# Small-K projections of a ten-stage audio tower: three bf16 products on 128 rows become one fp32 product on 64

### What is the reference?

```python
h = L0_tok(x)                                     # 8 heads; 1536 tokens in three groups of 512
h = h + L0_attn(_layernorm(h), ...)               # "sparse": tanh, w_in, top 30% of tokens, scan
h = h + L0_ffn(_layernorm(h), ...)                # 4 experts + a shared MLP
h = h + L1_attn(_layernorm(h), ...)               # 8 heads of 8
h = h + L1_ffn(_layernorm(h), ...)                # 8 experts, gelu
h = h + L2_attn(_layernorm(h), ...)               # one head of 64
h = h + L2_ffn(_layernorm(h), ...)                # causal attention + 8 experts (silu(x w1) * (x w3)) w2
h = h + L3_attn(_layernorm(h), ...)               # one head of 64
h = h + L3_ffn(_layernorm(h), ...)                # 16 experts, 2 of them kept for each token

def L3_ffn(x, gate_w, gate_b, w1, b1, w2, b2, gamma, beta):
    topk_vals, topk_idx = jax.lax.top_k(x @ gate_w + gate_b, 2)
    topk_w = jax.nn.softmax(topk_vals, axis=-1)
    h = jax.nn.relu(jnp.einsum('bsh,ehf->bsef', x, w1) + b1)        # 64 -> 128 for each expert
    expert_out = jnp.einsum('bsef,efh->bseh', h, w2) + b2           # 128 -> 64
    sel = jnp.take_along_axis(expert_out, topk_idx[:, :, :, None], axis=2)
    y = x + jnp.sum(topk_w[..., None] * sel, axis=2)
    return (y - mean(y)) / jnp.sqrt(var(y) + 1e-5) * gamma + beta
```

### What does the change do?

Features and weights stay fp32. `normed_done` writes each token's 64 features twice side by side; four fp32 transposes then put the same features on rows 0 to 63 and 64 to 127 of `xt`. Each projection of 512 tokens is one fp32 matmul on one 64-row strip; two that follow each other use different strips and banks. Products with the tokens as the stationary operand (`values`, gates) are one fp32 matmul each on strip 0. The splitting of tokens on VectorE, ScalarE and GpSimd and that of weights at the start are gone, and ScalarE and VectorE each copy half of the turned tokens.

```diff
-        w_ab = sb("w_ab", [P, CHIP_N], BF16)
-        w_ca = sb("w_ca", [P, CHIP_N], BF16)
+        w_two = sb("w_two", [P, CHIP_N])
...
-        def mm3(pe, o, w, xt, start=True, stop=True):
-            ab, ca = w
-            pe.matmul(o, ab, xt[:, 0, :], start=start, stop=False)
-            pe.matmul(o, ab, xt[:, 1, :], start=False, stop=False)
-            return pe.matmul(o, ca, xt[:, 2, :], start=False, stop=stop)
-        def mm3t(pe, o, xt, t, w):
-            ab, ca = w
-            c = slice(t * P, (t + 1) * P)
-            pe.matmul(o, xt[:, 0, c], ab, start=True, stop=False)
-            pe.matmul(o, xt[:, 1, c], ab, start=False, stop=False)
-            return pe.matmul(o, xt[:, 2, c], ca, start=False, stop=True)
+        def strip64(j):
+            return slice(64 * j, 64 * j + 64)
+        def features_by(pe, o, w, xt, j):
+            return pe.matmul(o, w[strip64(j)], xt[strip64(j), :], start=True, stop=True)
+        def tokens_by(pe, o, xt, t, w, j=0):
+            r = strip64(j)
+            return pe.matmul(o, xt[r, t * P:(t + 1) * P], w[r], start=True, stop=True)
...
-                ps = pair.take(pe, st, n, "turn", src)[:].bitcast(BF16)
-                for s in range(3):
-                    for t in range(NT):
-                        two = L.ahead[:, s, src * NT + t, :] if st == "tok" else \
-                            L.parts[:, t, 2 * s:2 * s + 2, :].rearrange("p a d -> p (a d)")
-                        mm = pe.transpose(ps[:, s * 512 + t * P:s * 512 + (t + 1) * P], two, identb[:, :])
+                ps = pair.take(pe, st, n, "turn", src)
+                for t in range(NT):
+                    twice = L.ahead[:, src * NT + t, :, :] if st == "tok" else L.twice[:, t, :, :]
+                    c = 512 * (t // 2) + P * (t % 2)
+                    mm = pe.transpose(ps[:, c:c + P], twice.rearrange("p a d -> p (a d)"), W("ident"))
...
                 for j in range(tiles):
-                    mm = mm3(pe, ps[:, j * 512:(j + 1) * 512], SW(*w[j]), L.xt[src])
+                    mm = features_by(pe, ps[:, j * 512:(j + 1) * 512], SW(*w[j]), L.xt[src], j)
...
-                    act.activation(L.parts[:, :, 1:5:3, :], L.parts[:, :, 0:1, :].broadcast_to([P, NT, 2, 64]), ACT.Copy)\
-                        .then_inc(*part1_copied.inc(st, L.n))
...
-                    copy(L.xt[src][:, 0:2, :].rearrange("p a b -> p (a b)"), ps[:, 0:1024]).then_inc(*pair.free(st, L.n, "turn", src))
+                    copy(L.xt[src][:, 0:256], pair.view(st, L.n, "turn", src)[:, 0:256]).then_inc(*pair.free(st, L.n, "turn", src))
...
-            for c in range(-(-CHIP_N // CHUNK)):
-                a, b = c * CHUNK, min((c + 1) * CHUNK, CHIP_N)
...
-                start(dve.tensor_copy(p1, f))
-                start(dve.tensor_tensor(y, f, p1, ALU.subtract), *(("free", c + 2) if c + 2 < -(-CHIP_N // CHUNK) else ()))
-                start(dve.tensor_copy(p2, y))
-                start(dve.tensor_tensor(w_ca[0:64, a:b], y[0:64], p2[0:64], ALU.subtract))
-                start(dve.tensor_copy(w_ca[64:P, a:b], p1[64:P]))
-                start(dve.tensor_copy(w_ab[0:64, a:b], p1[0:64]))
-                start(dve.tensor_copy(w_ab[64:P, a:b], p2[64:P]))
...
-            def split_tokens(st, L):
-
-                T, x32 = NT, L.normed[:, :, :]
-                finish(dve, dve.tensor_copy(L.parts[:, 0:T, 0, :], x32), part1_ready, st, L.n)
-                step(dve.tensor_tensor(L.cent[:, 0:T, :], x32, L.parts[:, 0:T, 0, :], ALU.subtract))
-                step(dve.tensor_copy(L.parts[:, 0:T, 2:4, :], bcast(L.cent[:, 0:T, :], [P, T, 2, 64])))
-                dve.tensor_tensor(L.parts[:, 0:T, 5, :], L.cent[:, 0:T, :], L.parts[:, 0:T, 2, :], ALU.subtract)\
-                    .then_inc(*parts_ready.inc(st, L.n))
+            def normed_done(st, L):
+                dve.tensor_copy(L.twice, L.normed[:, :, :].unsqueeze(2).broadcast_to([P, NT, 2, 64])).then_inc(*normed_ready.inc(st, L.n))
...
-                dve.tensor_copy(L.xt[src][:, 2, :], ps[:, 1024:1536]).then_inc(*pair.free(st, L.n, "turn", src))
+                dve.tensor_copy(L.xt[src][:, 256:512], ps[:, 512:768]).then_inc(*pair.free(st, L.n, "turn", src))
```

More of the change, by code:

```diff
@@ L100 @@
 STAGES = ["tok", "sparse", "ffn0", "l1", "ffn1", "l2", "causal", "ffn2", "l3", "ffn3"]
-CHUNK = 1024
 def pieces2():
@@ L321, in SW @@
             b = n if b is None else b
-            return w_ab[:, at + a:at + b], w_ca[:, at + a:at + b]
+            return w_two[:, at + a:at + b]
         class Lane:
@@ L333, in __init__ @@
                 self.stat = sb(f"stat_{n}", [P, 4, 12])
-                self.xt0 = sb(f"xt0_{n}", [P, 3, 512], BF16)
+                self.xt0 = sb(f"xt0_{n}", [P, 512])
                 self.v64 = sb(f"v64_{n}", [P, NT, 65])
@@ L341, in __init__ @@
                 ahead = sb(f"ahead_{n}", [P, 2304])
-                self.ahead = ahead[:, :].bitcast(BF16).rearrange("p (s t c) -> p s t c", s=3, t=12)
                 self.ahead_sq = ahead[:, 0:768].rearrange("p (t d) -> p t d", t=12)
-                self.x = ahead[:, 768:1536].rearrange("p (t d) -> p t d", t=12)
+                self.ahead = ahead[:, 0:1536].rearrange("p (t a d) -> p t a d", t=12, a=2)
+                self.x = ahead[:, 1536:2304].rearrange("p (t d) -> p t d", t=12)
                 self.ahead_stat = sb(f"ahead_stat_{n}", [P, 4, 12])
@@ L356, in __init__ @@
                 self.half = slice(64 * n, 64 * n + 64)
-                self.parts = part(0, 768, BF16).rearrange("p (t a d) -> p t a d", t=NT, a=6)
+                self.twice = part(0, 512).rearrange("p (t a d) -> p t a d", t=NT, a=2)
                 self.sq = part(4864, 256).rearrange("p (t d) -> p t d", t=NT)
@@ L366, in __init__ @@
                 self.xo_part = [part(4736 + 32 * a, 64, BF16) for a in (0, 2)] + [part(5120, 64, BF16)]
-                self.xt = [self.xt0[:, :, :]] + [rows[:, 768 * k:768 * k + 768].bitcast(BF16).rearrange("p (a c) -> p a c", a=3)
-                                                 for k in range(2)]
+                self.xt = [self.xt0[:, :]] + [rows[:, 512 * k:512 * k + 512] for k in range(2)]
         prob_t = sb("prob_t", [P, 4096])
@@ L374, in audio_tower @@
         power_t = prob_t[0:NST, 3712:3712 + NST]
-        f_t = prob_t[:, 0:2048].rearrange("p (a c) -> p a c", a=2)
-        pm_t = prob_t[:, 2048:3072].bitcast(BF16).rearrange("p (a c) -> p a c", a=2)
         y_t = lanes[0].arena[:, 4096:6144].rearrange("p (a c) -> p a c", a=2)
@@ L386, in audio_tower @@
         bias_t = prod[0:64, 0:192]
-        ahead_left = prod[:, 192:960].rearrange("p (t d) -> p t d", t=12)
         def start_signal(name):
@@ L393, in audio_tower @@
         loaded = semaphore("loaded")
-        staged = [semaphore("staged0"), semaphore("staged1")]
+        weights = semaphore("weights")
         placed = semaphore("placed")
-        packed = [semaphore("packed0"), semaphore("packed1")]
         set_v = start_signal("set_v")
@@ L420, in audio_tower @@
         rstd_ready = signal("rstd_ready")
-        part1_ready = signal("part1_ready")
         xp_used = signal("xp_used")
         xp_split = signal("xp_split")
-        part1_copied = signal("part1_copied")
-        parts_ready = signal("parts_ready")
+        normed_ready = signal("normed_ready")
         ahead_ready = signal("ahead_ready")
@@ L526, in _ @@
             pe.wait_ge(scan_loaded, 16)
+            pe.wait_ge(weights, 16 * 21)
             for L in lanes:
@@ L533, in turn_features @@
                 if st != "tok":
-                    pe.wait_ge(*part1_copied.at(st, n))
-                    pe.wait_ge(*parts_ready.at(st, n))
-                ps = pair.take(pe, st, n, "turn", src)[:].bitcast(BF16)
-                for s in range(3):
-                    for t in range(NT):
-                        two = L.ahead[:, s, src * NT + t, :] if st == "tok" else \
-                            L.parts[:, t, 2 * s:2 * s + 2, :].rearrange("p a d -> p (a d)")
-                        mm = pe.transpose(ps[:, s * 512 + t * P:s * 512 + (t + 1) * P], two, identb[:, :])
+                    pe.wait_ge(*normed_ready.at(st, n))
+                ps = pair.take(pe, st, n, "turn", src)
[3 more added lines that the diff above has]
+                    mm = pe.transpose(ps[:, c:c + P], twice.rearrange("p a d -> p (a d)"), W("ident"))
                 mm.then_inc(*pair.fill(st, n, "turn", src))
@@ L556, in values @@
                 for t in range(NT):
-                    mm = mm3t(pe, ps[:, t * cols:(t + 1) * cols], L.xt[src], t, SW(w))
+                    mm = tokens_by(pe, ps[:, t * cols:(t + 1) * cols], L.xt[src], t, SW(w))
                 mm.then_inc(*pair.fill(st, L.n, "v", src))
@@ L563, in own_scores @@
                 for j, w in enumerate(("l1_q", "l1_k")):
-                    w = [a.rearrange("p (h c) -> p h c", c=32)[:, :, 0:8] for a in SW(w)]
+                    w = SW(w).rearrange("p (h c) -> p h c", c=32)[:, :, 0:8]
                     for t in range(NT):
```

(83 more changed lines are left out.)

### What does the profiler show before the change?

The page is one execution under the profiler, slowest core; times in us unless marked ns, Lnnn a source line. Parts: engine busy times, 40 slices in busy tenths (PEclk is TensorE's granted clock), DMA queues, the critical chain, the costliest instruction groups (busy, mean ns, idle before and its releaser), DMA issues.

```text
span 5979.2 us, 71312 instructions
## 1 busy us (share of the span) xinstructions
PE 4448.4 (74%) x26656; PEld 2032.1 (34%) x26656; DVE 3541.3 (59%) x9109; ACT 2178.5 (36%) x3863; POOL 735.5 (12%) x778
## 2 busy tenths in 40 slices
PE   1867778768777687776787777867778677886777
PEld 0333332333333333333333333333333334333343
DVE  5665556655567555665556655666456655566655
ACT  1524235232353334432343423434234342352422
POOL 4210012000210003000030000310003100031000
PEclk9978789778888788886888868988789787897878
DMA  4000000000000000000000000000000000000000
GB/s 86 1 1 1 1 8 1 1 1 1 8 1 1 1 1 8 1 1 1 1 8 1 1 1 1 8 1 1 1 1 8 1 1 1 1 8 1 1 1 2
DMA packets 51328, 25.38 MB, mean 4 GB/s; under 512 B 45451, under 2 KB 49803, under 8 KB 50827
## 3 DMA queue, kind: packets, MB, share of 16 engines
q1 hardware_dynamic: 50955, 20.44, 1.6%
HBM read 16.02 MB, written 4.42 MB: 3 GB/s over the span
## 4 chain that ended last, share of the span: by engine, by line
PE 65%; DVE 25%; issue 4%; ACT 4%; DMA 1%; SPq 1%; POOL 0%; DVEq 0%
PE pair L634 9%; PE heads_bank L657 7%; PE pair L606 7%; PE pair L447 5%; PE pair L448 4%; PE pair L449 4%; PE pair L541 4%; DVE mc_t L1582 3%; PE heads_bank L864 2%; PE pair L902 2%; PE turned_bank L634 2%; PE heads_bank L984 2%; PE pair L783 2%; DVE arena L1816 2%; PE heads_bank L866 1%
## 5 line engine op out<-in xcount | busy, mean ns | idle before, releaser
L1582 DVE TENSOR_REDUCE mc_t<-pair 128x1 f32<-128x512 f32 (+3 forms) x1504 | 925.6, 657 | 337.6 <-PE pair L606 234.7
L1050 ACT ACTIVATE prob_t<-pair 128x512 f32<-128x512 f32 (+3 forms) x1528 | 800.9, 575 | 734.2 <-PE pair L634 411.2
L606 PE MATMUL pair<-arena 32*128 32x512 f32 (+3 forms) x3008 | 1002.2, 656 | 12.2 <-DVE prod L1938 11.3
L634 PE MATMUL pair<-q_t,arena 32*128 32x512 f32 (+3 forms) x3056 | 941.7, 623 | 0.0
L1269 POOL TENSOR_TENSOR stat<-stat,minus_half 128x4 f32<-128x4 f32 x208 | 224.6, 1082 | 4966.6 <-DVE stat L1527 4866.2
L541 PE MATMUL pair<-identb,arena 128*128 128x128 bf16 x1728 | 207.1, 308 | 667.9 <-ACT arena L1031 647.4
L657 PE MATMUL heads_bank<-prob_t,arena 128*9 128x512 f32 (+4 forms) x3584 | 455.3, 580 | 22.3 <-ACT prob_t L1050 16.8
L1721 DVE TENSOR_TENSOR arena<-arena,pair 128x1024 f32<-128x1024 f32 (+1 forms) x304 | 348.0, 1188 | 196.4 <-PE pair L783 195.1
L447 PE MATMUL pair<-xt,w_ab 128*128 128x512 bf16 (+2 forms) x1040 | 439.2, 422 | 11.0 <-DVE prod L1938 4.7
L448 PE MATMUL pair<-xt,w_ab 128*128 128x512 bf16 (+2 forms) x1040 | 432.9, 416 | 0.0
L449 PE MATMUL pair<-xt,w_ca 128*128 128x512 bf16 (+2 forms) x1040 | 427.9, 411 | 0.0
(11 more groups left out here) (359 smaller groups left out, 7429.8 us busy)
## 6 DMA issues: line engine op xcount, KB each, us to landing
ahead<-in_x SPq DMA_DIRECT2D x18, 384.0 KB, 3.8
prob_t<-in_split SPq DMA_DIRECT2D x6, 512.0 KB, 3.5
skew<-prob_t SPq DMA_DIRECT2D x1, 2264.0 KB, 26.4
whole<-in_whole SPq DMA_DIRECT2D x1, 2099.0 KB, 8.0
out<-rows SPq DMA_DIRECT2D x16, 128.0 KB, 2.0
scan_t<-skew SPq DMA_DIRECT2D x1, 1224.0 KB, 6.7
rope<-in_whole SPq DMA_DIRECT2D x8, 64.0 KB, 2.8
prob_t<-in_split SPq DMA_DIRECT2D x16, 32.0 KB, 2.2
```

Of the source, the lines that this page charges most:

```text
L606: mm = pe.matmul(ps[:, 0:cols], q[strip(h), it * P:(it + 1) * P], k[strip(h), 0:cols], start=True, stop=st != "causal")
L634: mm = pe.matmul(ps[:, c0:512], k[strip(h), jt * P:(jt + 1) * P], q[strip(h), c0:512], start=True, stop=st != "causal")
L1050: act.activation(pb, ps, ACT.Exp, scale=0.25 if st == "causal" else 1.0).then_inc(*pair.free(st, i, "e", jt, h))
L1582: dve.tensor_reduce(neg, ps, AX.X, ALU.max, negate=True).then_inc(*pair.free(st, i, "m", it, h))
```

### What were the times without the change?

| | |
|---|---|
| median of 3 runs | 5977.58 us (5975.33 to 5979.92) |
| profiled execution | 5981.18 us, span 5979.2 us |
| TensorE, busy share of the span | 74% (weight loads 34%) |
| VectorE, ScalarE, GpSimd | 59%, 36%, 12% |
| granted TensorE clock, mean | 0.826 of full speed |
| chain that ended last, by engine | TensorE 65%, VectorE 25%, issue 4%, ScalarE 4% |
| of that chain, lines 447, 448, 449 (`mm3`) | 4.8%, 4.4%, 4.3% |
| line 447 (one of the three of `mm3`) | 1040 matmuls, mean 422 ns |
| line 541 (transposes) | 2304 matmuls; 667.9 us idle before the 1728 that do not belong to tok, 647.4 us of it ended by line 1031 |

### What was expected?

TensorE was taken to bound the kernel, with waits at stage fronts. Sum: 8 x 47 + 20 = about 400 us saved, less 0 to 100 us for clock; predicted 5560 us, between 5430 and 5700, 0.94 faster.

### Did it help?

The kernel now needs 0.74% more time.

The changed kernel takes 6022.50 us (median of 4 runs, 6021.10 to 6024.41), the kernel before 5978.65 us beside it (5975.33 to 5979.92): ratio 1.0074, with a 95% interval of 1.0062 to 1.0086. It is slower, by 44 us or 0.7%, where about 400 us less had been forecast.

A forecast was written before the change was run, and what follows sets the result against it.

The forecast's parts named there:

- less some 0 to 100 us for a lower granted clock when TensorE idles more: Whole kernel: a deduction of 0 to 100 us from the forecast gain of about 400 us.
- strongest way to a slower kernel: Expert stages: strips don't overlap, thinner TensorE work lowers the clock, second layers take twice their time: 6050 us; slower 0.04.
- the sum: Forecast gain over the kernel: 8 x 47 + 20 = about 400 us, less 0 to 100 us for clock.
- 0.88 us one after the other, 0.44 us if the two strips run side by side: Pair of fp32 projections at full clock, against 1.29 us in bf16; 65 pairs a turn: 27 to 55 us less TensorE work.
- 30 us a turn from the pairs: Projection pairs, showing in ffn3 and likely ffn2, hardly in ffn1's first layer: 30 us saved a turn on the path.
- Small products (values, gates) lose perhaps 3 us: Values and gates: one fp32 load replaces three short bf16 products, a loss of perhaps 3 us.
- The fronts did shorten: Stage fronts: one copy, four transposes and half-size evictions save some 2.3 us, in nine stages about 20 us a turn.
- ffn1 moved little: ffn1's first layer hardly moves: ScalarE's gelu takes 1.29 us a pair, just what the products took.
- Dropping the split of the weights: Kernel start: without the weight split perhaps 20 us are saved, once.

### Why was the prediction wrong?

**The main cause: TensorE's clock in two stages.** The forecast was 5560 us and the kernel took 6022.5. Before the change, the stages l2 and l3 opened with 24 bf16 transposes and with projections as bf16 matmuls on all 128 rows, three of 512 columns for each, and during these the granted clock rose from 0.50 to 1.00 (1.2 to 2.4 GHz). After it the front is 8 fp32 transposes and fp32 products on 64 rows, and the clock stayed at 0.50 through all of l2 and l3 in every turn. Four groups of attention matmuls that follow, not touched by the change, went from 228.4 to 444.3 us. Without that loss the change is a gain: with 12 overwritten bf16 matmuls added at the front of these stages the kernel took 5764.9 us, with 24 overwritten bf16 transposes 5767.6 us, each some 255 us less than the changed kernel although work was added. With fp32 matmuls on 64 rows in the same place, 5.4 us of them, it took 6109.8 us, and the clock did not rise. The clock is not the whole miss: even the kernels with the clock back stay some 205 us above 5560 us, about 50 of them the added work in the first (16 fronts of 3.17 us). The two prices below go towards the rest; no run takes it apart exactly.

**The step that failed: "less some 0 to 100 us for a lower granted clock when TensorE idles more".** Both the size and the reason were wrong. The loss was 216 us, and the clock was not lost to idling: the score group of l3 kept TensorE busy for 13.80 of 13.80 us at 0.50. It was lost because the work that had preceded the rise was replaced. The Trainium skill ("TensorE: Matmul & The Clock Gate", Part 1: The HAM clock gate) says that the granted share of the clock is set by how busy TensorE has been recently. The rows here do not agree with that as it stands, for TensorE was busy by the profile and slow; the measurement decides. Which property of the replaced work counted, its data type or its 128 rows, stays open. It is not fp32 as such: in the stage causal of the changed kernel the clock rose to 1.00 in every turn behind fp32 transposes and fp32 products of 128 weight columns.

The forecast's strongest way to a slower kernel had named the clock, with 6050 us, but for the expert stages, where it changed little (ffn1 0.74 before and 0.76 after, ffn2 0.86 and 0.82, ffn3 0.79 and 0.75, in turn 5), and together with strips that do not overlap, while here they did. The loss came in the plain attention stages, for which the sum had no clock term, so that 6050 lies near 6022.5 by chance.

**The price of a pair of projections was read wrong: "0.88 us one after the other, 0.44 us if the two strips run side by side".** It came from 16 records in 7.07 us. The profile writes two records for each fp32 matmul, so those were 8 matmuls of 0.88 us, and a pair is 1.77 us in turn and at best 0.88 side by side. Measured at full clock, in the run with the added bf16 matmuls, a pair on two strips takes about 1.0 us (4 records, then the next group: 2815.95 to 2816.95), against 1.29 us for six bf16 products. The strips do overlap, but the saving is about 0.3 us a pair and not 0.4 to 0.85. In ffn3 one round of two pairs went from 5.10 to 4.75 us, and now goes through ScalarE; the chain before and after:

```profile
3017.78 0.54 PE pair L783 x4
...
3022.88 0.54 PE pair L783 x4
```

```profile
3013.35 1.08 PE pair L441 x4
3014.52 1.27 ACT arena L1149 x2
...
3018.10 1.08 PE pair L441 x4
```

The forecast had counted 30 us a turn from the pairs, 240 us in 8 turns, chiefly in ffn3 and ffn2. With their shorter fronts included, ffn3 gave 16.1 us in 8 turns and ffn2 58.1.

**"Small products (values, gates) lose perhaps 3 us" a turn was too little.** Before, 12 bf16 products with 8 columns took 0.35 us at full clock (2719.87 to 2720.22), 0.09 us for three; at the lower level three with 64 columns took 0.16 us (2769.56 to 2769.72). One fp32 product takes 0.26 us at full clock and 0.47 us at the lower one (8 records in 1.03 and 1.90 us, four products). Issuing all 832 a second time cost 308.6 us, 0.37 us each. On these numbers they took back (0.37 - 0.16) x 832 = 175 us to (0.37 - 0.09) x 832 = 233 us, 22 to 29 us a turn; that is an estimate, since a part of the 308.6 us may be a lower clock in l1. ffn0, which lost 13.5 us, opens with eight of them at the lower level, 3.50 us. The weight loads show a part of it:

```profile
L446 PEld LDWEIGHTS pair<-w_two,xt 64*128 64x128 f32 x1408 | 253.2, 277 | 99.1 <-issue 81.6 <-DVE arena L1899 8.9 <-DVE mc_t L1532 6.1
```

277 ns each, twice for a product, against 105 ns for the bf16 loads that they replace. The Trainium skill ("TensorE: Matmul & The Clock Gate", Weight-path perf modes) says that the fast weight load is not used for fp32. The rows agree in direction, 277 against 105 ns, though they hold waiting and two clock levels too.

**What was right.** The fronts did shorten: at ffn1 from 5.97 to 3.25 us up to the first product, 2.7 us where 2.3 were forecast, of which the slower gate products left 1.6 us at the first gelu. ffn1 moved little, 19.6 us in 8 turns, as forecast from ScalarE's gelu. Dropping the split of the weights gave more than the forecast 20 us: the first turn starts at 79.0 us instead of 133.9. Outside l2 and l3 the change gained 178 us in all, 55 of them at the start, so 123 us or 15 us a turn in the stages, where the sum had 47 a turn; l2 and l3 lost 217 us, and that turned the sign.

### What carries over to other kernels?

When a change replaces the matmuls at the front of a stage, look in the trace for the place where the granted clock rises before it, and price what follows, until the clock falls again, at both levels; here 216 us hung on matmuls that the diff doesn't name. Read it stage by stage: the same change left the clock down in l2 and l3 and let it rise in causal. An fp32 matmul is counted as two records, so divide by calls and not by records. One fp32 product for three bf16 ones paid here at 512 columns and on two strips, 1.0 against 1.29 us a pair, and not at 8 columns, 0.26 against 0.09 us.

### What did the runs show of the hardware that was not expected?

- Adding overwritten work made the kernel 4.3% faster (6022.5 to 5764.9 us): 3.17 us of bf16 matmuls in each of 16 fronts, after which the clock stood at 1.00 instead of 0.50.
- TensorE busy with fp32 matmuls on 64, 65 and 128 rows from 2918.8 to 2969.9 us, with gaps of no more than 0.4 us, stayed at 1.2 GHz in l3; with the added bf16 matmuls ahead of them, the same matmuls ran through the stage at 2.4 GHz (7.08 and 7.03 us a group). In causal of the same changed kernel fp32 matmuls alone preceded a rise to 2.4 GHz.
- With the query, key and value products of l2 and l3 alone in fp32, in the kernel before, the clock failed to rise in l2 and still rose in l3 (6057.8 us). Which part of a front is enough differs by stage, and what decides it was not settled.
